# Mixture-of-experts rows: normalise two tiles ahead, split into f16 parts before the turn, and turn by three f16 products

**Profile.** The page is one execution under the profiler, slowest core; times in us unless marked ns, Lnnn a source line. Parts: engine busy times, 40 slices in busy tenths (PEclk is TensorE's granted clock), DMA queues, the critical chain, the costliest instruction groups (busy, mean ns, idle before and its releaser), DMA issues.

```text
span 610.9 us, 26528 instructions
## 1 busy us (share of the span) xinstructions
PE 514.9 (84%) x9552; PEld 454.2 (74%) x9553; DVE 464.6 (76%) x1401; ACT 415.8 (68%) x1090; POOL 336.4 (55%) x494
## 2 busy tenths in 40 slices
PE   5598998578998988899888989730999999999994
PEld 4598896457777767677776767520999999999993
DVE  4776967458898888899898988654677878788782
ACT  4455653359788888698888989520677777777772
POOL 2669765024788878688878788871122322323222
PEclk9988997579999999899999999955799999999998
DMA  8624123233334433333334433003122222222210
GB/s 205 167 48 79 30 35 81 59 74 76 77 75 94 95 91 68 86 89 83 83 86 94 94 91 81 19 25 97 34 71 71 60 71 56 69 67 58 65 50 2
DMA packets 96409, 45.17 MB, mean 74 GB/s; under 512 B 70012, under 2 KB 90790, under 8 KB 96314
## 3 DMA queue, kind: packets, MB, share of 16 engines
q1 hardware_dynamic: 87444, 35.02, 25.7%
q0 software_dynamic: 8032, 8.38, 4.6%
q10 hardware_dynamic: 838, 0.48, 0.3%
HBM read 28.02 MB, written 12.66 MB: 67 GB/s over the span
## 4 chain that ended last, share of the span: by engine, by line
PE 59%; POOL 12%; issue 9%; DVE 9%; ACT 6%; DMA 2%; ACTq 1%; SPq 0%; POOLq 0%; DVEq 0%
PE bank L1885 11%; PE bank L1646 6%; PE bank L1771 5%; PE bank L1758 4%; PE bank L1761 3%; ACT pa L1017 3%; PE bank L1863 3%; PE bank L1864 3%; PE bank L1865 3%; PE bank L1868 3%; PE bank L1867 3%; PE bank L1558 2%; PE bank L1588 2%; PE bank L1654 2%; POOL otl L872 2%
## 5 line engine op out<-in xcount | busy, mean ns | idle before, releaser
L883 POOL DMA_INDIRECT out<-res,r x49 | 48.3, 985 | 140.0 <-DVE res L1502 136.6
L1017 ACT ACTIVATE pa<-bank,seen_now 119x468 f32<-119x468 f32 x128 | 83.2, 650 | 43.1 <-PE bank L1646 41.0
L1090 ACT ACTIVATE hf<-bank,b1T 128x128 f32<-128x128 f32 x294 | 81.4, 376 | 33.6 <-PE bank L1868 33.6
L1204 DVE TENSOR_REDUCE mxa<-bank 119x3 bf16<-119x468 f32 x128 | 81.4, 636 | 11.7 <-PE bank L1659 11.1
L1646 PE MATMUL bank<-moving,tabst 32*64 32x156 f16 (+1 forms) x768 | 69.8, 236 | 22.1 <-ACT pa L1017 10.4
L1646 PEld LDWEIGHTS bank<-moving,tabst 32*64 32x64 f16 (+1 forms) x768 | 43.1, 104 | 41.1 <-issue 28.8
L1885 PE MATMUL bank<-w_hi,hh 128*128 x294 | 72.3, 246 | 0.2 <-DVE hl L1495 0.2
L1495 DVE TENSOR_TENSOR hl<-hf,hh 128x384 f16<-128x384 f32 x98 | 54.6, 559 | 23.3 <-ACT hh L1095 21.4
L1885 PE MATMUL bank<-w_lo,hh 128*128 x294 | 72.3, 246 | 0.0
L1885 PE MATMUL bank<-w_hi,hl 128*128 x294 | 72.3, 246 | 0.0
L1646 PE MATMUL bank<-q,tabmv 32*55 32x156 f16 (+1 forms) x768 | 68.7, 232 | 0.0
(11 more groups left out here) (274 smaller groups left out, 2054.1 us busy)
## 6 DMA issues: line engine op xcount, KB each, us to landing
wstage<-in_L_ffn_W SPq DMA_DIRECT2D x32, 192.0 KB
r<-routed SPq DMA_DIRECT2D x49, 96.5 KB, 1.9
wstage<-in_L_ffn_W SPq DMA_DIRECT2D x16, 288.0 KB, 4.0
xi<-in_x SPq DMA_DIRECT2D x6, 576.0 KB, 11.6
moving<-ptm SPq DMA_DIRECT2D x32, 83.2 KB
vimg<-vt SPq DMA_DIRECT2D x12, 219.4 KB, 2.6
tok<-txtd SPq DMA_DIRECT2D x32, 59.5 KB
v<-vimg SPq DMA_DIRECT2D x64, 27.8 KB
```

The lines of the kernel that those rows point to most:

```text
L1017: act.activation(pa[a.slot(2)][j][:], bank[4][0:NAT, 0:HG * SK], ACT.Exp, scale=float(D) ** -0.5 / QK_SCALE ** 2, bias=gone).then_inc(exp_ ...
L1090: last = act.activation(hf[s][:, fc, :], bank[2 + 2 * s + c][:, m * P:(m + 1) * P], ACT.Gelu, bias=b1T[:, bass.ds(ex * FC + fc, 1)], scale ...
L1204: dve.tensor_reduce(mxa[f.slot(2)][0:NAT, :, 32 * j + DH], bank[3 if f.c < EARLY else 7][0:NAT, 0:HG * SK].rearrange("p (g n) -> p g n", g ...
```

**Timings so far.**

| what | value |
|---|---|
| median of 3 runs | 616.71 us (614.64 to 617.74) |
| profiled execution, its span | 612.72 us, 610.9 us |
| busy share: PE, DVE, ACT, POOL | 84%, 76%, 68%, 55% |
| 430 to 595 us: PE busy, granted clock | 164.71 of 165 us, 0.99 |
| the same stretch: DVE, ACT, POOL busy | 129.96, 121.91, 44.34 us |
| VectorE in it, mean of one: normalise 128x256 (L1472) | 417 ns |
| VectorE: hl, 128x384 (L1495); res (L1502) | 558 ns; 418 ns |
| VectorE: the two remainders (L1479, L1480) | 280, 295 ns |
| ScalarE: rounding hh 128x384 (L1095), xeh 128x256 (L1080) | 523, 384 ns |
| GpSimd, in attention: subtraction 128x468 (L872) | 1086 ns |

**Reference program.**

```python
def _L0_ffn_ref(x, Ws, bs, W1, b1, W2, b2):          # D = 192, F = 768, E = 8 experts
    xt = x.reshape(-1, d)                            # 32 * 165 = 5280 rows
    probs = jax.nn.softmax(xt @ Ws + bs, axis=-1)
    routes = jnp.argmax(probs, axis=-1)
    prob_max = jnp.max(probs, axis=-1)
    h = jax.nn.gelu(jnp.einsum('td,edf->etf', xt, W1) + b1[:, None, :], approximate=False)
    y = jnp.einsum('etf,efd->etd', h, W2) + b2[:, None, :]
    out = jnp.take_along_axis(y, routes[None, :, None], axis=0)[0]
    return (out * prob_max[:, None]).reshape(b, s, d)
...
h = concatenate([image tokens, text tokens])
h = h + attention(_layernorm(h))
h = h + _L0_ffn_ref(_layernorm(h), Ws, bs, W1, b1, W2, b2)
```

**Change tried.** VectorE normalises tiles two ahead and 192 columns instead of 256. ScalarE rounds the normalised tile to f16, and GpSimd subtracts to get the remainder; both are joined in one f16 tile of 384 columns. TensorE turns it by three f16 products with an identity, into two banks; ScalarE and VectorE only copy them out, independently. In VectorE's step the normalisation moves to between the first and the second hl. A tile is loaded by one transfer instead of two that overlapped. VectorE also makes an f16 identity once, early on.

```diff
@@ -56,7 +56,7 @@
 DE = EN + D
 H_RSTD, H_PROB, H_ID = DE, DE + 1, DE + 2
 VW = H * 32 + DE
-R_X, R_RSTD, R_PROB, R_ID = 1, 257, 258, 259
+R_X, R_RSTD, R_PROB, R_ID = 1, 193, 194, 195
 RS = 6
 NT = T // P + E
 NW = NT // RS + 1
@@ -205,6 +205,7 @@
         seen = sb("seen", [NAT, B, 2])
         seen_now = [sb(f"seen_now{i}", [NAT, 2]) for i in range(XS)]
         sel = sb("sel", [P, P], F16)
+        ident_h = sb("ident_h", [P, P], F16)
         padrow = sb("padrow", [P, ROW])
         tabst = sb("tabst", [P, HG, 2, NAT + 1], F16)
         tabmv = sb("tabmv", [P, 3 * HG, NAT + 1], F16)
@@ -256,8 +257,9 @@
         mv = [sba(f"moving{i}", [P, 3 * HG, SK], F16) for i in range(XS)]
         V = [sba(f"v{i}", [P, 2, H, 32]) for i in range(XS)]
         attend_ctx.close()
-        R = [sb(f"r{i}", [P, ROW + D - P]) for i in range(RS)]
-        xe = [sb(f"xe{i}", [P, 2 * P]) for i in range(2)]
+        R = [sb(f"r{i}", [P, ROW]) for i in range(RS)]
+        xe = [sb(f"xe{i}", [P, D]) for i in range(2)]
+        xs = [sb(f"xs{i}", [P, 3 * P], F16) for i in range(2)]
         xeh = [sb(f"xeh{i}", [P, 2, P], F16) for i in range(2)]
         xel = [sb(f"xel{i}", [P, P], F16) for i in range(2)]
         hf = [sb(f"hf{i}", [P, FC, P]) for i in range(2)]
@@ -441,7 +443,8 @@
         words_ready = sem("words_ready")
         tiles = sem("tiles")
         r_in = [sem(f"r_in{i}") for i in range(RS)]
-        e_norm, e_T, e_hi, e_lo = ev("e_norm"), ev("e_T"), ev("e_hi"), ev("e_lo")
+        e_norm, e_round, e_rest, e_T, e_hi, e_lo = (ev("e_norm"), ev("e_round"), ev("e_rest"), ev("e_T"), ev("e_hi"),
+                                                    ev("e_lo"))
         e_h = ev("e_h", 2)
         e_gelu = ev("e_gelu", 2)
         e_hh = ev("e_hh")
@@ -679,19 +682,18 @@
             pad_tiles(sp, 0)
 
             def estep(t, h, y):
-                if t.exists(NT):
+                if t.exists(NT + 1):
                     if t.r is None and t.c == 0:
                         for i in range(XS):
                             sp.wait_ge(scattered[i], 32 * (B // XS))
                         for i, n in enumerate((E // 2, E // 2, 1)):
                             sp.wait_ge(pads_out[i], 16 * n)
                         sp.wait_ge(tiles, 1)
-                    if t.plus(-RS).exists(NT):
+                    if t.plus(-RS).exists(NT + 1):
                         sp.wait_ge(e_out[t.slot(RS)], t.plus(-RS).of(RS) * 16 + 16)
                     row = sp.value_load(tl[0:1, bass.ds(t.lin(1), 1)] if t.r is not None
-                                        else tl[0:1, t.c:t.c + 1], min_val=0, max_val=E * CAP)
-                    sp.dma_start(R[t.slot(RS)][:, 0:D + 1], routed[bass.ds(row, P), 0:D + 1]).then_inc(r_in[t.slot(RS)], 16)
-                    sp.dma_start(R[t.slot(RS)][:, D + 1:], routed[bass.ds(row, P), P + 1:ROW]).then_inc(r_in[t.slot(RS)], 16)
+                                        else tl[0:1, min(t.c, NT - 1):min(t.c, NT - 1) + 1], min_val=0, max_val=E * CAP)
+                    sp.dma_start(R[t.slot(RS)][:], routed[bass.ds(row, P), :]).then_inc(r_in[t.slot(RS)], 16)
 
             expert_steps(sp, estep)
 
@@ -875,7 +877,16 @@
 
             pool.dma_start(routed[E * CAP:E * CAP + P, :], padrow[:]).then_inc(pads_out[2], 16)
 
+            def rest_of_rows(n):
+
+                s = n.slot(2)
+                e_round.wait(pool, n)
+                pool.tensor_tensor(xs[s][:, D:2 * P], xe[s][:, P:D], xs[s][:, P:D], ALU.subtract)
+                pool.tensor_tensor(xs[s][:, 2 * P:], xe[s][:, 0:P], xs[s][:, 0:P], ALU.subtract).then_inc(e_rest.sem, 1)
+
             def estep(t, h, y):
+                if t.plus(1).exists(NT):
+                    rest_of_rows(t.plus(2))
                 if y.exists(NT):
                     e_res.wait(pool, y)
                     s = y.slot(RS)
@@ -883,6 +894,8 @@
                     pool.indirect_dma_start(out, bass.IndirectOffsetOnAxis(R[s][:, R_ID:R_ID + 1].bitcast(I32), 0),
                                             res[y.slot(3)][:], None, bounds_check=T - 1, oob_is_err=False).then_inc(e_out[s], 16)
 
+            rest_of_rows(Turn(0))
+            rest_of_rows(Turn(1))
             expert_steps(pool, estep)
             for s in range(RS):
                 pool.wait_ge(e_out[s], 16 * ((NT - s + RS - 1) // RS))
@@ -1073,6 +1086,12 @@
 
             expert_of = expert_reader(act)
 
+            def round_rows(n):
+
+                e_norm.wait(act, n)
+                e_T.wait(act, n.plus(-2))
+                act.activation(xs[n.slot(2)][:, 0:D], xe[n.slot(2)][:], ACT.Copy).then_inc(e_round.sem, 1)
+
             def estep(t, h, y):
                 if t.exists(NT):
                     e_T.wait(act, t)
@@ -1093,8 +1112,12 @@
                     e_gelu.wait(act, h)
                     e_y.wait(act, h.plus(-2))
                     act.activation(hh[s][:, 3:, :], hf[s][:, 3:, :], ACT.Copy).then_inc(e_hh2.sem, 1)
+                if t.plus(1).exists(NT):
+                    round_rows(t.plus(2))
 
             act.wait_ge(words_ready, 1)
+            round_rows(Turn(0))
+            round_rows(Turn(1))
             expert_steps(act, estep)
 
 
@@ -1300,6 +1323,7 @@
                 if j == 1:
                     dve.tensor_scalar(neg_id[:], ident, -1.0 / MAX_SCALE, None, ALU.mult)
                     dve.tensor_scalar(sel[:], ident, con[:, K_K2M:K_K2M + 1], None, ALU.mult)
+                    dve.tensor_copy(ident_h[:], ident)
                     dve.tensor_copy(tri[:], con[:, K_TRI:K_TRI + P]).then_inc(const_ready, 1)
                 if j == 2:
                     dve.wait_ge(late_ready, 1)
@@ -1467,20 +1491,19 @@
             def normalize(n):
 
                 s = n.slot(RS)
-                dve.wait_ge(r_in[s], n.of(RS) * 32 + 32)
-                e_T.wait(dve, n.plus(-2))
-                dve.tensor_scalar(xe[n.slot(2)][:], R[s][:, R_X:R_X + 2 * P], R[s][:, 0:1],
+                dve.wait_ge(r_in[s], n.of(RS) * 16 + 16)
+                e_round.wait(dve, n.plus(-2))
+                e_rest.wait(dve, n.plus(-2))
+                dve.tensor_scalar(xe[n.slot(2)][:], R[s][:, R_X:R_X + D], R[s][:, 0:1],
                                   R[s][:, R_RSTD:R_RSTD + 1], ALU.add, ALU.mult).then_inc(e_norm.sem, 1)
 
             def estep(t, h, y):
                 if t.exists(NT):
-                    e_hi.wait(dve, t)
+                    e_T.wait(dve, t)
                     e_h.wait(dve, t.plus(-2))
-                    dve.tensor_tensor(xel[t.slot(2)][:], bank[0][:, 0:P], xeh[t.slot(2)][:, 0, :], ALU.subtract)
-                    dve.tensor_tensor(xeh[t.slot(2)][64:P, 1, :], bank[0][64:P, P:2 * P], xeh[t.slot(2)][64:P, 1, :],
-                                      ALU.subtract).then_inc(e_lo.sem, 1)
-                if t.plus(1).exists(NT):
-                    normalize(t.plus(1))
+                    dve.tensor_copy(xel[t.slot(2)][:], bank[1][:, 0:P]).then_inc(e_lo.sem, 1)
+                if t.r is None and t.c == 0:
+                    normalize(t.plus(2))
                 if h.exists(NT):
                     s = h.slot(2)
                     for c in range(2):
@@ -1504,6 +1529,7 @@
                                              op0=ALU.mult, op1=ALU.add).then_inc(e_res.sem, 1)
 
             normalize(Turn(0))
+            normalize(Turn(1))
             expert_steps(dve, estep)
 
 
@@ -1845,13 +1871,16 @@
 
             def estep(t, h, y):
                 if t.exists(NT):
-                    e_norm.wait(pe, t)
+                    e_rest.wait(pe, t)
+                    e_hi.wait(pe, t.plus(-1))
                     e_lo.wait(pe, t.plus(-1))
-                    for k in range(2):
-                        last = pe.transpose(bank[0][:, k * P:(k + 1) * P], xe[t.slot(2)][:, k * P:(k + 1) * P], ident)
+                    for k in range(3):
+                        last = pe.matmul(bank[k // 2][:, k % 2 * P:(k % 2 + 1) * P], xs[t.slot(2)][:, k * P:(k + 1) * P], ident_h[:],
+                                         start=True, stop=True)
                     last.then_inc(e_T.sem, 1)
                 if h.exists(NT):
                     s = h.slot(2)
+                    e_hi.wait(pe, h)
                     e_lo.wait(pe, h)
                     ex = expert_of(t, h)
                     e_gelu.wait(pe, h.plus(-2))
```

**Forecast.** TensorE was taken as the bound before, with the ring of row buffers making it wait after the change: 616.7 + 10 us of waits - 1.5 us absorbed, about 625 us, range 614 to 631.

**After the run.** The edit cost 1.6% of the run time.

The kernel after took 624.67 us (median of 20 runs, 619.4 to 630.63), the kernel before 616.64 us (20 runs beside them): a ratio of 1.0157, 95% interval 1.0123 to 1.0192, so about 1.6% slower. The prediction was 625 us. The page of the profiled execution after, whose span is 622.9 us, has these rows: busy time and share of each engine, then shares of the chain that ended last, two groups of instructions, and a transfer row.

The account below looks back on a forecast made before the run.

Parts of the forecast that it names:

- The round: Experts' stage, res through scatter, reload and normalisation to the next res: 7.3 to 7.4 us per two tiles, 3.67 to 3.7 each.
- the ring: Row buffers in the experts' stage: without slack, since reload awaits the landed scatter and normalisation asks two tiles ahead.
- Two branches: Experts' stage: the way through rounding and GpSimd's subtractions to its scatter is by estimate as long as that through hl and res.
- The cheaper turning: TensorE in the experts' stage: three f16 products take 0.17 us against 0.22, saving 0.05 a tile, 2.5 us over 49 tiles.
- The size of the waits: Experts' stage: 43 reloaded tiles times 0.23 us, about 10 us, of which some 1.5 us are absorbed by work already ahead.
- The way to TensorE: Experts' stage: TensorE, gapless before at 3.46 us a tile, will wait for rows, 0.23 us for each of 43 reloaded tiles.
- The first tile: Start of the experts' stage: costs about nothing; the longer chain before turning is met by two VectorE remainders no longer formed after.

**Why the prediction was right, and where a step was off.**

**The main cause.** The change normalises a tile two steps ahead of its use, and the six row buffers, which were enough for one step, are too few for two. A buffer is loaded again only after its scatter has landed, so scatter, landing, load, normalisation and the work up to the next scatter form a round of 7.34 us for every two tiles, 3.67 us a tile, where TensorE alone needs 3.41. The stage of the experts grew from 188.8 to 199.0 us. When the buffers were freed as soon as VectorE had read them, before the scatter, with all else of the change kept, the kernel took 612.39 us instead of 624.67, and its stage 186.4 us.

**The round, right.** The forecast followed the ring in the kernel before, from VectorE's res to scatter, reload, normalisation and the next res, and made it 7.3 to 7.4 us. After the change it is 7.34 us. No single piece became slow: the piece from scatter to next load was 3.16 us before and after. What changed is how many tiles the round has to span. The DMA: Bandwidth & Descriptors page of the Trainium skill puts a fixed part of about 2.0 us on a transfer issued from GpSimd, whatever its size (section Anatomy of one DMA — SWDGE (gpsimd) path). The scatters here agree: their median is 2.4 us from issue to landing.

**Two branches, right, though no sum was given for the second.** The forecast held the way through the rounding and GpSimd's subtractions to be about as long as the way through VectorE's hl and res. The chain of the kernel after runs through the subtractions, a round of 7.34 us; with them left out the round was 7.37 us through hl and res, and the kernel took 622.82 us. Neither branch alone can be blamed.

**The cheaper turning, right in size and lost all the same.** Three f16 products take 0.17 us in place of 0.22 for two f32 transposes, as the forecast had it from the cost of one f16 product. With the row buffers freed before the scatter a tile takes 3.41 us, 0.05 less than the 3.46 before, and the stage 2.4 us less. In the kernel after, TensorE waits, and the gain cannot be seen.

**The size of the waits, a step that was off.** The forecast took 43 reloaded tiles times 0.23 us, about 10 us, for the waits, and gave 1.5 us back for work already ahead. In the profiled pair the waits were larger: from the first scatter to the 47th it is 172.0 us in place of 160.4, 11.6 us more. Ahead of the first scatter and behind the 47th it is 1.3 us less, about what the forecast gave back, though no run shows that this is work done ahead. The stage grew by the rest, 10.2 us. A tile took 3.72 us in the mean where the round gives 3.67, and the chain holds long landings, where the medians are 1.9 us for a load and 2.4 for a scatter:

```profile
466.88 3.71 DMA r<-routed
...
472.67 3.00 DMA out<-res,r
```

The medians of all runs differ by 8.0 us, and the ratio of 1.0157 stands for 9.7, so the waits may be smaller in other executions; that is not shown. That the median came within 0.4 us of the forecast is partly luck: the runs after spread from 619.4 to 630.63 us.

**The way to TensorE, not as told.** The forecast let TensorE wait for the rows themselves. The products that turn them show no wait from 430 to 600 us. The rows hold VectorE first: its program has the normalisation ahead of the second hl (the f16 remainder of the gelu's output, made in two halves), so that half comes late, and TensorE needs it for the second half of W2. Four rows of the kernel after show it, one of VectorE, two of TensorE's weight loads and the loop's branch on TensorE:

```profile
537.51 0.55 DVE L1520 TENSOR_TENSOR hl<-hf,hh 128x384 f16<-128x384 f32 x1
...
538.12 0.10 PEld L1914 LDWEIGHTS bank<-w_hi,hh 128*128 128x128 f16 x1 [0.22 <-DVE hl L1520]
...
540.12 0.10 PEld L1892 LDWEIGHTS bank<-xeh,w_hi 128*128 x1 [1.10 <-issue]
...
L493 PEldq COMPARE_BRANCH  x1: 212/212/212, 538.4 to 538.4; - x1
```

(PEldq is the part of TensorE that steps through its program.) The wait for hl is short, 0.22 us. But TensorE's program is held there too, and at this place, where the loop over tiles begins anew, it has much to do between the products: it branches (538.4), loads the next expert numbers (539.1) and works out the slices of W1 (until 540.1). The products still at hand end sooner, and TensorE idles for 1.10 us. From 450 to 600 us its weight loads wait 7.5 us ahead of W1 and 2.9 us within W2, together 10.4 us, some 0.26 us for each of 40 tiles and most of what a tile lost. The profile puts five waits ahead of W1 on ScalarE's gelu; but in this one the same instructions, from the branch to the first weights of W1, take no longer (538.4 to 540.12) than with the buffers freed early (574.2 to 575.99), so the gelu does not lengthen it. ScalarE does stand at the rounding until VectorE has normalised (31.0 us from 450 to 600 us), with its next copy of a turned tile and the gelu behind it; whether that alone would hold TensorE was not tried. Five waits of 1.1 to 1.2 us at the loop's start make up 5.7 of the 10.4 us; the pace is the ring's all the same.

**The first tile, right.** The longer chain ahead of the first turn makes it come 3.74 us after the first load (423.94 to 427.68) in place of 3.09 (422.14 to 425.23), but the first scatter comes 16.3 us after it in place of 16.6, which fits the forecast's reason, that VectorE's two remainders no longer follow the turn.

**What to carry to other kernels.**

Before a stage is moved ahead by one item, count the ring that feeds it: add up the time from the last read of a buffer to its release, reload and first use, and on to the last read that follows in the program, and compare it with the items by which it may lag times the pace. Here a round of 7.3 us does not fit two tiles at 3.46 us (6.9 us); the order before let it span three (10.4 us). Then look at what releases the buffer: copying the one column that the scatter needed (0.15 us on VectorE) let the buffer go a scatter earlier, and turned 1.6% slower into 0.4% faster (interval 0.03% to 0.85%). Where an engine works its program in order, look for the wait's origin one engine further back: here the late rows show at TensorE as a wait for hl and as time in which it waits for nothing that the profile shows.

**What the runs showed that was not expected.**

With the change kept and the row buffers freed before the scatter, a tile is 0.05 us shorter than before within the loop, yet its mean over 40 tiles is 3.46 us against 3.48, only 0.02 less. At every sixth tile, where the loop begins anew, TensorE is late ahead of the first W1 product. The chain of that kernel from 574 to 580 us:

```profile
575.71 0.17 PE bank L1880 x3
575.88 0.12 issue
576.00 0.23 PE bank L1894
576.23 0.06 PE bank L1895
```

That is 0.12 + 0.23 - 0.06 = 0.29 us once in six tiles. In the kernel before, the same place cost 0.14 - 0.06 = 0.08:

```profile
572.62 0.22 PE bank L1851 x2
572.84 0.14 PE bank L1863
```

The difference, 0.21 us, is most of the 6 x 0.05 = 0.3 us that the cheaper turning gives in six tiles. The traces show what fills it: TensorE's own program at the loop's start, which branches, loads the next expert numbers and works out the slices of W1. The branches, before and with the change:

```profile
L490 PEldq COMPARE_BRANCH  x1: 213/213/213, 571.1 to 571.1; - x1
...
L494 PEldq COMPARE_BRANCH  x1: 212/212/212, 574.2 to 574.2; - x1
```

From there to the first weights of W1 it is about 1.65 us before (to 572.75) and 1.8 us with the change (to 575.99). The products ahead of W1 cover 1.49 + 0.22 us of it before, and 1.49 + 0.17 with the change. So the program's part grew by some 0.15 us while the cover shrank by 0.05. One of the instructions that came in is a second wait for semaphores, since TensorE now also waits until ScalarE has copied its part of the turned tile; no run without it was made.

GpSimd's small subtractions cost more than in proportion to their columns: 301 ns for 64 columns and 418 for 128, where 468 columns take 1084. A line through the first two leaves, by estimate, 0.18 us that does not depend on the columns.
